# Routing in four single steps, roots behind the second exponential, and three smaller moves in the mixing part of a graph layer

## The diff under test

Routing is split anew: four parts, each in a loop step of its own (0, 1, 2 and 3 steps after the group's logits), and groups start at least three steps apart, so that the last group starts a step later and the loop has two steps more. The first choice is made in part 0 from the logits less their maximum (a value of zero or more is the largest). Part 1 takes the sum and the second maximum from the exponentials, before they are divided by the sum, and leaves at once the difference that the second exponential needs. Part 2 makes the second choice, the scan and the weights; part 3 the positions. Linked operations per group go from 21 to 19. On ScalarE a step begins with the normalisation, then the second exponential, and then the next pair's root. Graph rows of a pair are one operation, and SyncE reads the first two table addresses ahead of its wait for the scatters.

```diff
--- before.py
+++ after.py
@@ -1,6 +1,7 @@
 import concourse.bass as bass
 from concourse import mybir
 from contextlib import ExitStack
+import itertools
 
 FP32 = mybir.dt.float32
 FP32R = mybir.dt.float32r
@@ -58,9 +59,10 @@
 LW = KC * F
 EW = 3 * LW
 ROUNDS = 3 * E
-AL_STEPS, R_STEPS = 6, 21
-ROUTE_STEPS = (0, 1, 9, 15)
-ROUTE = {end - 1: g for g, end in enumerate(ENDS)}
+AL_STEPS, R_STEPS = 6, 19
+STARTS = list(itertools.accumulate((end + 1 for end in ENDS), lambda last, own: max(own, last + 3)))
+ROUTE = {at: g for g, at in enumerate(STARTS)}
+LAST = STARTS[-1] + 4
 STATS_AT = {c: max(0, -(-(CH * c - 7) // 2)) for c in range(2, CHUNKS)}
 PREP_EPS, PREP_BO, PREP_W = 1, 15, 20
 POOL_C = 17
@@ -478,6 +480,7 @@
             fill_up(0)
             sp.wait_ge(tab_done, 1)
             sp.wait_ge(fill_out[0], 16 * (E + 1))
+            early = [sp.value_load(tab_row[0:1, 0, h:h + 1], min_val=0, max_val=E * REG) for h in range(HB)]
             for g in range(GROUPS - RB, GROUPS):
                 sp.wait_ge(sc_out[g % RB], scattered(g))
                 sp.wait_ge(x2_out[g % RB], stored(g))
@@ -487,7 +490,7 @@
                 if n == PAIRS:
                     sp.wait_ge(tab_done, 2)
                 for h in range(HB):
-                    first = sp.value_load(tab_row[0:1, k, j * HB + h:j * HB + h + 1], min_val=0, max_val=E * REG)
+                    first = early[h] if n == 0 else sp.value_load(tab_row[0:1, k, j * HB + h:j * HB + h + 1], min_val=0, max_val=E * REG)
                     if h == 0 and n >= U:
                         sp.wait_ge(*added(n - U))
                         if n - U < PAIRS:
@@ -744,26 +747,26 @@
                 act.activation(xTr[:, :, :, 0:P], quad(pt[i % 2])[:, :, :, 0:P], ACT.Copy).then_inc(xT2_done, 1)
 
             def step(i):
+                if 0 <= i - 1 < PR:
+                    normal2(i - 1)
+                if i - 1 in ROUTE:
+                    b = ROUTE[i - 1]
+                    n = 2 * SIZES[b]
+                    act.wait_ge(d_ready, b + 1)
+                    act.activation(tw[:, 5, 0:n], tw[:, 4, 0:n], ACT.Exp).then_inc(ex3_done, 1)
                 if i < PR:
                     stdev2(i)
-                if 0 <= i - 1 < PR:
-                    normal2(i - 1)
                 if 0 <= i - 2 < PR:
                     relu(i - 2)
                 if 0 <= i - 1 < PR:
                     evict2(i - 1)
-                if i - 2 in ROUTE:
-                    b = ROUTE[i - 2]
+                if i in ROUTE:
+                    b = ROUTE[i]
                     n = 2 * SIZES[b]
                     act.wait_ge(lgx_ready, b + 1)
                     act.activation(lg[:, 2, 0:n, :], lg[:, 1, 0:n, :], ACT.Exp).then_inc(ex2_done, 1)
-                if i - 3 in ROUTE:
-                    b = ROUTE[i - 3]
-                    n = 2 * SIZES[b]
-                    act.wait_ge(d_ready, b + 1)
-                    act.activation(tw[:, 5, 0:n], tw[:, 4, 0:n], ACT.Exp).then_inc(ex3_done, 1)
-
-            for i in range(PR + 4):
+
+            for i in range(LAST):
                 step(i)
 
 
@@ -1003,11 +1006,9 @@
                     dve.wait_ge(v_ready, T)
                 if i >= 2:
                     dve.wait_ge(x2_done, i - 1)
-                for h in range(2):
-                    last = dve.tensor_tensor(y2[i % 2][:, h, :].rearrange("p (h n) -> p h n", n=GC),
-                                             x2in[:, i % SLOTS, h, :].rearrange("p (h n) -> p h n", n=GC),
-                                             gsum[:, 2 * i + h, :].unsqueeze(1).to_broadcast([P, GH, GC]), ALU.add)
-                last.then_inc(y2_done, 1)
+                dve.tensor_tensor(y2[i % 2].rearrange("p l (h n) -> p l h n", n=GC),
+                                  x2in[:, i % SLOTS, :, :].rearrange("p l (h n) -> p l h n", n=GC),
+                                  gsum[:, 2 * i:2 * i + 2, :].unsqueeze(2).to_broadcast([P, 2, GH, GC]), ALU.add).then_inc(y2_done, 1)
 
             graph_rows(0)
             for c in range(KC):
@@ -1045,49 +1046,53 @@
                 dve.wait_ge(fin2_done, 2 * i + 1)
                 dve.scalar_tensor_tensor(row[:, :, C_NMR], mv[:, part, 0], -1.0, row[:, :, C_R], ALU.mult, ALU.mult).then_inc(fin2_done, 1)
 
+            routed = [0]
+
             def route(b, part):
+
                 m = 2 * SIZES[b]
                 row = xr[b % RB][:, 0:m, :]
                 lgp = lg_ps[b % 2][:, 0:m, :]
                 lg0, lg1, lg2, lg3 = [lg[:, i, 0:m, :] for i in range(4)]
                 tws = [tw[:, i, 0:m] for i in range(8)]
-                n = [b * R_STEPS + ROUTE_STEPS[part]]
-
                 def link(ins):
-                    n[0] += 1
+
+                    routed[0] += 1
                     ins.then_inc(step_done, 1)
-                    dve.wait_ge(step_done, n[0])
-
-                def choose(k, prob):
-
-                    link(dve.reduce_max(tws[2 + k], prob, axis=AX.X))
-                    link(dve.tensor_tensor(lg0, prob, bc(tws[2 + k], EP), ALU.is_equal))
-                    link(dve.tensor_tensor(lg1, lg0, desc[:, :].unsqueeze(1).to_broadcast([P, m, EP]), ALU.mult))
-                    link(dve.reduce_max(tws[6], lg1, axis=AX.X))
-                    return dve.tensor_tensor(oh[:, k, :, 0:m].rearrange("p e g -> p g e"), lg1, bc(tws[6], EP), ALU.is_equal)
-
+                    dve.wait_ge(step_done, routed[0])
+
+                def first(k):
+
+                    link(dve.reduce_max(tws[6], lg0, axis=AX.X))
+                    return dve.tensor_tensor(oh[:, k, :, 0:m].rearrange("p e g -> p g e"), lg0, bc(tws[6], EP), ALU.is_equal)
+
+                order = desc[:, :].unsqueeze(1).to_broadcast([P, m, EP])
                 if part == 0:
                     dve.wait_ge(lg_done, 2 * ENDS[b])
                     link(dve.reduce_max(tws[0], lgp, axis=AX.X))
                     dve.tensor_tensor(lg1, lgp, bc(tws[0], EP), ALU.subtract).then_inc(lgx_ready, 1)
                     dve.tensor_copy(row[:, :, C_TOK].bitcast(I32), tok_all[:, tiles_of(b)[0]:tiles_of(b)[0] + m])
+                    dve.wait_ge(lgx_ready, b + 1)
+                    link(dve.scalar_tensor_tensor(lg0, lg1, 0.0, order, ALU.is_ge, ALU.mult))
+                    link(first(0))
                 elif part == 1:
                     dve.wait_ge(ex2_done, b + 1)
                     link(dve.reduce_sum(tws[1], lg2, axis=AX.X))
+                    link(dve.scalar_tensor_tensor(lg3, oh[:, 0, :, 0:m].rearrange("p e g -> p g e"), -4.0, lg2, ALU.mult, ALU.add))
                     link(dve.reciprocal(tws[1], tws[1]))
-                    link(dve.tensor_tensor(lg3, lg2, bc(tws[1], EP), ALU.mult))
-                    link(choose(0, lg3))
+                    link(dve.reduce_max(tws[3], lg3, axis=AX.X))
+                    dve.scalar_tensor_tensor(tws[4], tws[3], -1.0, tws[1], ALU.add, ALU.mult).then_inc(d_ready, 1)
                 elif part == 2:
-                    link(dve.scalar_tensor_tensor(lg2, oh[:, 0, :, 0:m].rearrange("p e g -> p g e"), -4.0, lg3, ALU.mult, ALU.add))
-                    link(choose(1, lg2))
-                    dve.tensor_tensor(tws[4], tws[3], tws[2], ALU.subtract).then_inc(d_ready, 1)
+                    link(dve.tensor_tensor(lg1, lg3, bc(tws[3], EP), ALU.is_equal))
+                    link(dve.tensor_tensor(lg0, lg1, order, ALU.mult))
+                    link(first(1))
                     dve.tensor_tensor_scan(cum[:, :, :, :].rearrange("p k e g -> p (k e g)"), carry[:, :, :].rearrange("p a g -> p (a g)"),
                                            oh[:, :, :, :].rearrange("p k e g -> p (k e g)"), 0.0, ALU.mult, ALU.add).then_inc(oh_ready, 1)
-                else:
                     dve.wait_ge(ex3_done, b + 1)
                     link(dve.tensor_scalar(tws[7], tws[5], 1.0, None, ALU.add))
                     link(dve.reciprocal(row[:, :, C_W], tws[7]))
-                    dve.tensor_tensor(row[:, :, C_W + 1], tws[5], row[:, :, C_W], ALU.mult)
+                    link(dve.tensor_tensor(row[:, :, C_W + 1], tws[5], row[:, :, C_W], ALU.mult))
+                else:
                     dve.wait_ge(rk_done, b + 1)
                     got = cum[:, :, :, 0:m].bitcast(FP32)
                     link(dve.scalar_tensor_tensor(rk[:, :, :, 0:m], got, -1.0, bc(rk_ps, m), ALU.add, ALU.add))
@@ -1096,21 +1101,19 @@
                     dve.tensor_copy(pos0[:, b % RB, 0:m], posf[:, 0, 0:m])
                     dve.tensor_copy(row[:, :, C_POS].bitcast(I32), posf[:, 1, 0:m]).then_inc(row_ready, 1)
                     link(dve.tensor_tensor(base[:, :, :], base[:, :, :], got[:, :, :, m - 1], ALU.add))
-                if part < 3:
-                    assert n[0] == b * R_STEPS + ROUTE_STEPS[part + 1], (part, n[0])
-                else:
-                    assert n[0] == (b + 1) * R_STEPS, n[0]
-
-            for i in range(PR + 4):
+            for i in range(LAST):
                 if i < PR:
                     mixed_rows(i)
```

(15 more changed lines are left out.)

## The computation

```python
x = x + gnn(xn) + mix(xn)                 # mix: six small weight products folded into one 256x256 product
f = layernorm(x)
rh = relu(f @ router_w1 + router_b1)
p = softmax(rh @ router_w2 + router_b2)   # 6 experts
top_w, top_i = top_k(p, 2)
w = softmax(top_w)                        # w2/w1 = exp(p2 - p1)
x = x + sum_k w[k] * expert[top_i[k]](f)
```

## The kernel as it stood

| what | time |
|---|---|
| median of three runs | 752.59 us |
| the profiled execution, its own time | 754.05 us |
| span of its profile | 751.9 us |
| TensorE, matmul busy | 670.3 us (89%) |
| VectorE busy | 554.2 us (74%) |
| ScalarE busy | 442.1 us (59%) |
| GpSimd busy | 448.3 us (60%) |
| VectorE busy in 350 to 390 us | 32.3 of 40 us |
| TensorE busy in 350 to 390 us | 34.4 of 40 us |

### One profiled run, no edit

How to read it: one execution, slowest core, us unless ns; L and a number is a source line. 1 busy time by engine, 2 the same in 40 slices (tenths; PEclk the granted TensorE clock), 3 DMA queues, 4 the chain that set the end, 5 groups by cost and what they waited for, 6 DMA issues and landing times.

```text
span 751.9 us, 15726 instructions
## 1 busy us (share of the span) xinstructions
PE 670.3 (89%) x4705; PEld 619.2 (82%) x4705; DVE 554.2 (74%) x1427; ACT 442.1 (59%) x879; POOL 448.3 (60%) x392
## 2 busy tenths in 40 slices
PE   2987999999999979889875199999999999999993
PEld 2877788888888867867754189999999999999993
DVE  5784679988888876787776257777777777777773
ACT  2655567677777636666773155665656656656651
POOL 3565488876666400425466478888888855555555
PEclk9999999999999999989995579999999999999997
DMA  8887644454443268677744568666546956654443
GB/s 209 199 189 141 153 129 126 141 137 126 128 125 112 72 219 278 187 238 241 220 114 130 138 200 192 125 129 119 113 81 106 177 109 94 95 89 59 50 44 37
DMA packets 90672, 104.68 MB, mean 139 GB/s; under 512 B 27195, under 2 KB 74745, under 8 KB 90593
## 3 DMA queue, kind: packets, MB, share of 16 engines
q1 hardware_dynamic: 58049, 70.98, 33.7%
q0 software_dynamic: 32544, 32.70, 25.3%
HBM read 53.25 MB, written 52.26 MB: 140 GB/s over the span
## 4 chain that ended last, share of the span: by engine, by line
PE 77%; DVE 10%; ACT 3%; DMA 3%; POOL 3%; issue 2%; SPq 1%; POOLq 0%; DVEq 0%; ACTq 0%
PE kv_ps L1361 10%; PE kv_ps L1362 10%; PE kv_ps L1363 10%; PE pt L1353 6%; PE d_ps L1225 6%; PE kv_ps L1202 5%; PE kv_ps L1205 5%; PE kv_ps L1203 5%; PE xt_ps L1353 3%; PE kv_ps L1302 2%; PE pt L1202 2%; PE pt L1205 2%; PE pt L1203 2%; POOL tab L590 1%; DMA al_tab<-arena 1%
## 5 line engine op out<-in xcount | busy, mean ns | idle before, releaser
L1361 PE MATMUL kv_ps<-we_h,now_h 128*128 x648 | 193.5, 299 | 3.7 <-DVE now_l L1172 2.2
L1363 PE MATMUL kv_ps<-we_h,now_l 128*128 x648 | 184.3, 284 | 0.0
L1362 PE MATMUL kv_ps<-we_l,now_h 128*128 x648 | 184.2, 284 | 0.0
L1361 PEld LDWEIGHTS kv_ps<-we_h,now_h 128*128 128x128 f32 x648 | 125.1, 193 | 5.2 <-issue 5.2
L1362 PEld LDWEIGHTS kv_ps<-we_l,now_h 128*128 128x128 f32 x648 | 125.4, 193 | 0.0
L1363 PEld LDWEIGHTS kv_ps<-we_h,now_l 128*128 128x128 f32 x648 | 124.9, 193 | 0.0
L1152 DVE TENSOR_TENSOR work<-kv_ps,be 128x256 f32<-128x256 f32 x216 | 81.7, 419 | 53.3 <-PE kv_ps L1363 53.2
L612 POOL DMA_INDIRECT out_x<-work,arena x56 | 87.6, 1564 | 42.3 <-DVE work L1160 29.5
L792 ACT ACTIVATE now_h<-pt 128x512 fp32r<-128x512 f32 x54 | 32.4, 600 | 106.3 <-PE pt L1353 106.3
L558 POOL DMA_INDIRECT alg<-al_tab,src_all x50 | 62.3, 1246 | 39.0 <-DVE arena L941 14.8
L964 DVE TENSOR_REDUCE ss<-xring 125x16 f32<-125x1040 f32 x50 | 61.6, 1233 | 17.4 <-ACT xring L677 16.2
(11 more groups left out here) (253 smaller groups left out, 1829.2 us busy)
## 6 DMA issues: line engine op xcount, KB each, us to landing
arena<-tab SPq DMA_DIRECT2D x80, 131.0 KB, 2.8
xring<-in_x SPq DMA_DIRECT2D x26, 224.0 KB
we_h<-wt_h SPq DMA_DIRECT2D x6, 768.0 KB, 6.3
we_l<-wt_l SPq DMA_DIRECT2D x6, 768.0 KB, 8.7
xt_tab<-arena SPq DMA_DIRECT2D x7, 568.8 KB
weight_in<-tab SPq DMA_DIRECT2D x28, 131.0 KB, 2.6
out_x<-arena SPq DMA_DIRECT2D x12, 224.0 KB
staged<-in_ew SPq DMA_DIRECT2D x9, 256.0 KB, 5.3
```

Source lines behind the costliest of these rows:

```text
L1361: pe.matmul(outp, hi[:, c, :], we_h[:, w], start=c == 0, stop=False)
L1362: pe.matmul(outp, hi[:, c, :], we_l[:, w], start=False, stop=False)
L1363: last = pe.matmul(outp, lo[:, c, :], we_h[:, w], start=False, stop=c == KC - 1)
```

## Timing with the edit

Change in run time: +0.74%.

The changed kernel takes 758.47 us (median of four runs, 757.68 to 759.18) against 752.21 us for the kernel before on the same chip: a ratio of 1.0074, 95% interval 1.0055 to 1.0092.

The account below looks back on a forecast made before the run. VectorE's program order was taken to set the pace in the mixing part before the experts. The terms -7.5 + 1.4 - 1.0 gave about -7 us, so 745.5 us, between 740 and 751.5; faster 0.8, same 0.11, slower 0.09.

Parts of the forecast that it names:

- a step that the forecast's sum put at nothing: On ScalarE, fewer table switches, which the forecast counted as nothing.
- VectorE sets the pace, with two waits that matter: Mixing part: VectorE's program order sets the pace, 16.55 us a group, waiting for logits (2.63, 1.50 us) and ranks (0.69).
- About 1.0 us of routing work goes per group: VectorE's routing chain: 16 operations, 4.19 us, become four (about 1.0) and four (about 1.4), three (0.8) go into the first step.
- The wait for the ranks grows to 1.2 us: VectorE's wait for the ranks grows from 0.69 to some 1.2 us as weight operations, some 0.65 us, leave that step.
- 7.5 us over five intervals: Mixing loop: some 1.5 us saved a group over five intervals, the ranks' wait swallowing the logits' wait in groups of three.
- The end gives back 1.4 us: End of mixing: ranks of the group before the last follow the last logits; ten last scatters start about 1.4 us later.
- Early addresses save about 1 us: After the scatters: loading addresses early saves two or three loads like the 0.28 us one, about 1 us.
- The other side: roots held up, TensorE short of work, 757 us: ScalarE's roots behind the exponential delay each next pair's root 2 us a group; with the longer end 757 us; slower 0.09.

## Looking back

### Why the prediction was wrong

The forecast was 745.5 us, 7 us faster; the change made the kernel 6.3 us slower. **The main cause is a step that the forecast's sum put at nothing: ScalarE's new order.** The second exponential and the next pair's root now stand between the normalisation and the rest of ScalarE's step, the hidden layer's relu first of all. The relu needs neither exponential nor root, but now starts 1.72 us behind the exponential's start (0.21 us of exponential, 1.28 of table load, then the root), and TensorE's logits wait for the relu: five times between 290 and 400 us, 7.0 us in all, against none before. With the relu alone moved ahead of the exponential the kernel took 745.58 us, 13 us less than the changed kernel, and the loop over the pairs, from the first of VectorE's mixed rows to the last, fell from 121.79 to 111.70 us. In that shorter loop the 7.0 us of waits were gone, and TensorE's matmuls took 97.7 us instead of 101.2, at a granted clock of 0.91 instead of 0.86; how far each of the two made the 10.1 us was not separated. That this kernel came out at the forecast's number is chance: against the kernel before, its profile is 6.6 us shorter in the loop and 3.0 longer behind it, and 3.1 us came ahead of the first mixed rows, where this edit does not act.

The Trainium skill, page "PSUM — Partial Sum Buffer", section "Engine vs sequencer instructions", says that the queues of ScalarE and VectorE are strictly first in, first out. The trace agrees: the relu started at 372.70, behind the root's start at 372.50, though its input, the hidden layer's product, had ended at 369.12.

- *VectorE sets the pace, with two waits that matter.* True of the profile before, and too narrow: it held as long as TensorE got its relu in time. VectorE waited 2.1 us for the mixing product between 290 and 400 us before and 6.8 after, and 5.6 of the 6.8 are four waits that end 4.3 us after a wait of TensorE's for the relu ended; with the relu ahead it did not wait for it there.
- *About 1.0 us of routing work goes per group.* Right. In the group whose logits reach VectorE at 366.54 us (363.32 before) the added first choice, the second and the third step take 0.8, 1.1 and 2.0 us, 3.9 in all; the old chain and the weights took 4.2 and 0.65. The operations were miscounted, though: the second step and the choice with the scan have five each, not four, and take 1.1 and 1.5 us for the 1.0 and 1.4 they were given.
- *The wait for the ranks grows to 1.2 us.* Mis-sized, and the second cause. In the changed kernel it is 2.2 to 3.6 us in the first five groups, and still 1.3 to 2.8 with the relu ahead. The ranks come last but one in TensorE's step, behind mixing product, hidden layer and transposes. In the old kernel the ranks were there 0.6 to 1.1 us after VectorE asked. A likely reason, not tested by itself, is that VectorE's 4.2 us of routing in one step let TensorE catch up there, and that routing spread over several steps gives it no such lead. What was tested is where the ranks stand: with the ranks alone put at the head of TensorE's step the kernel took 750.61 us; with that and the relu, 740.33 us. The loop shortened by 10.1 and 5.2 us singly, and by 15.5 with both, so neither edit's gain is the other's.
- *7.5 us over five intervals.* With the relu out of the way the five intervals from logits to logits go from 99.7 us (before) to 94.2, a gain of 5.5, with 9.5 us of waits for the ranks where 6.0 had been counted. With the ranks at the head of the step as well they take 87.9, a gain of 11.8. In the changed kernel they take 106.3.
- *The end gives back 1.4 us.* It gave back 3.4: 16.28 us from the last mixed rows to the first of the ten last scatters, against 12.86. In the changed kernel VectorE waited 4.46 us for those ranks, behind the last logits. With these ranks alone moved ahead of the logits the stretch was 14.27 us; the other 1.4 us stay open.
- *Early addresses save about 1 us.* Right: from the last scatter to the experts' first transposes it takes 8.77 us, 1.2 less than before, and it is the table's second load that leaves sooner after the last scatter has landed (0.87 us instead of 2.10).
- *The other side: roots held up, TensorE short of work, 757 us.* This named the right engine and nearly the time, with a chance of 0.09 for slower. But VectorE nowhere waited for a root in the changed kernel's loop; what was held up was the relu. Reading what else stands behind the moved instruction would have shown it.

Fewer table switches were not worth the order: between 290 and 400 us the loads fell from 21 to 10. With ScalarE's order put back as before, and the routing in four steps kept, the kernel took 749.66 us and the loop 111.19 us, as long as with the fewer switches and the relu ahead. The Trainium skill, page "ScalarE: Activation LUTs", section "Table sets: the hidden batching unit", has the rule to do all work of one table set before switching. The trace agrees that there are fewer loads, but not that this alone makes the kernel faster. Of the two loads a group that went, the one ahead of the second exponential had ended 0.47 us before the exponential could start in the group shown. The one between the first exponential and the next root did hold the root up, by 0.58 us: the root started at 366.06 with the end of the load, and its statistics had ended at 365.48.

### What to carry to other kernels

When an instruction is moved behind a new wait on an in-order engine, list what follows it there and which engine waits for each; an instruction that needs neither the wait nor the moved one belongs ahead of both. A long chain on one engine may be the slack in which another catches up: before cutting it or spreading it, look up where the results that the chain's end waits for stand in the other engine's step. Then the small fix is often an order: two edits of order made of a change that lost 6 us one that won 12.

### What the runs showed of the hardware that was not expected

- A table load costs 1283 ns on average, and little more around it: the exponential ended at 371.19 and the root began at 372.50, 1.31 us later. The Trainium skill, page "ScalarE: Activation LUTs", section "What ACT_TABLE_LOAD costs", gives 1283 ns for the load, which the trace agrees with, and 1380 ns of drain beside it, 2.66 us in all; here the switch took 1.31, and the measurement decides.
- From the first to the last mixed rows TensorE's granted clock was 0.90 before, 0.86 after, 0.91 with the relu ahead and 0.95 with both moves. In the group shown the mixing product's matmuls began 0.12 us apart at the higher level (2.4 GHz) and, after the engine had idled 1.49 and then 1.39 us, 0.21 apart at the lower (1.2 GHz). They lay 0.21 apart as well after one wait of 1.11 us in the kernel before and of 1.57 with the relu ahead, but stayed at 0.12 after another wait of 1.11 us in the changed kernel. So the lower level alone is not what set the changed kernel apart: with the relu ahead the clock was that of the kernel before within 0.01, and the loop 6.6 us shorter.
- A pair's graph rows in one operation of 512 elements took 0.69 us; as two of 256 they took 0.76 together.
